# Scores, masks and maxima one unit further ahead, the keys' constant as a column, three DRAM sums in a fused attention and expert kernel

## The chip, the cores and the metric

The kernel runs on one core of one Trainium2 chip. The metric is the device time of one execution in microseconds (us), the median of several runs.

## The reference, cut to what matters

Two residual blocks over 16 sequences of 128 tokens with 256 features, all in fp32. The first is cross attention with 16 query heads, 4 key and value heads and 128 features a head:

```
q = rmsnorm(layernorm(x) @ Wq + bq) * qn_w          # per head
k = rmsnorm(ctx @ Wk + bk) * kn_w;  v = ctx @ Wv + bv
p = softmax(q @ k.T / sqrt(128) + mask)             # per sequence and head
x = x + (p @ v) @ Wo
```

The second is a mixture of experts. A router takes the 8 best of 64 (32 experts and 32 that do nothing) for each token; each real expert computes `silu(g) * u @ w_down` on its rows (at most 128), and each token gets the weighted sum of its experts' rows:

```
scores = softmax(layernorm(x) @ w_cls.T);  idx = top_k(scores + bias, 8)
w = 1.5 * scores[idx] / sum(scores[idx])
out = x + (1 + sum(w of the 32 that do nothing)) * sum_k w_k * expert[idx_k](layernorm(x))
```

## The kernel before, in words

**Stages.** First the weights are loaded and split into two fp16 parts. Then the attention runs in 64 units. A unit is one key head (NKV = 4) of one sequence: its four query heads, 128 queries against 128 keys each. Two sequences make a group of eight units (UPG). In the same slots the group before goes through residual, layer norm, router and row indices, and its rows are scattered into a DRAM table, 128 rows for each expert. Then come the 32 experts: each loads its 128 rows of the table, computes, and adds its 128 result rows into a DRAM accumulator by an indirect DMA with addition (L1075). Last, the accumulators are read, summed by DVE and stored.

**The slots.** Every engine runs the same list of slots `slot(i, r)` with U = 8 i + r. In slot U the engines work at different units: with AHEAD_S = 2, AHEAD_K = 5, AHEAD_Q = 6 (L53) the queries and the key/value projection are those of unit U+6 (L461, L496), the squares, norms and key transposes those of U+5 (L513 to L518, L591, L614 to L628), scores, masks, maxima, exponentials and reciprocals those of U+2 (L404, L914, L923, L635, L952), transposed probabilities and PV those of U (L393, L503), the output projection that of U-1 (L477). Slots 16 to 47 are a hardware loop over groups, the others are written out. There are slots with negative U ahead of unit 0 (fill) and slots past unit 57 in which parts fall away (drain).

**The order on each engine within a slot** is the order of the program. PE: transposes of the probabilities (L393), scores (L404), in r = 2 the transposes of the next group's inputs xT and cT (L413, L420), in r = 3 those of the router's rows, router products in r = 4 and r = 7, queries, output projection (in r = 2 and 3 the output projection first), key/value projection, PV, sums of squares (L515), key transpose (L518). DVE: oT_l (L890, low half of the attention output), the norm's arguments (L895 queries, L899 key), kT_l, four masks with scaling (L914, scores from PSUM into the buffer `prob`), pT_l (L884), the maximum (L923), q low parts (L939), kv_sb (L948), reciprocals of the sums (L952); between them, at points called side(0) to side(7), the residual, both layer norms, the router, and in r = 2 xT_l (L748) and cT_l (L753). ACT: k_sq with the sum of squares (L591), pT_h, in r = 2 xT_h and cT_h, qT_h, q_sq, v_h, the scaled key kn (L628, waits for the norm), four exponentials with their sums (L635, wait for the maximum), oT_h (L641), kT_h (L646). POOL (GpSimd): the power -1/2 of the norm's arguments (L1031), v_l (L1038), small powers for the layer norms, the scatters of the router's rows in r = 0 to 5 (3, 2, 3, 3, 3, 2 of 16; L1019), the normalisation of the probabilities (L1057).

There are two `prob` buffers; the masked scores, their exponentials and the normalised probabilities of a unit are all in the same one. Weights that are not needed at the start are split in slots of SPLIT_LATER, ACT's half after the exponentials, DVE's after the reciprocals.

**The sums.** Four DRAM accumulators. Number 0 holds the residual stream x and takes adds too, the others start as zeros. ACC_OF (L64) says which expert adds where; accumulator 0 has its last add at expert 20. The add of an expert waits for the add before it to the same accumulator to land (L1074). SP reads accumulator n once its adds have landed, in four pieces of 512 KB (L356 to L359); DVE adds accumulator n to accumulator 0 piece by piece (L988); SP stores each piece (L363).

Of the kernel before, what the change touches and what calls it, by code (L numbers as in the profile page):

```python
# [49 lines left out]
RK_MUL, RK_ADD = RK_C2 / (HD * Q_SCALE**2), RK_C2 * RMS_EPS  # L50


AHEAD_S, AHEAD_K, AHEAD_Q = 2, 5, 6  # L53
# [5 lines left out]
NACC = 4  # L59
# [4 lines left out]
ACC_OF = [(e + 1) % 3 for e in range(21)] + [1, 2, 3, 1, 2, 3, 1, 2, 3, 2, 3]  # L64
# [4 lines left out]
SPLIT_LATER = {-5: (3,), -4: (4,), -2: (5,), 0: (6,), 2: (7,), 4: (8,)}  # L69
# [4 lines left out]
def xattn_moe_program(nc, x, ctx_in, mask, Wq, bq, Wk, bk, Wv, bv, Wo, qn_w, kn_w, w_cls, bias, w_gu, w_dn, out):  # L74
# [3 lines left out]
    with ExitStack() as stack:  # L78
# [3 lines left out]
        def sem(name):  # L82
# [31 lines left out]
        ssk = sb("ssk", [P, 1])  # L114
# [5 lines left out]
        prob = [sb(f"prob{n}", [P, HPG, P]) for n in range(2)]  # L120
# [51 lines left out]
        ld_acc = [[sem(f"ld_acc{n}_{c}") for c in range(4)] for n in range(NACC)]  # L172
# [14 lines left out]
        kv_done, kv_copied, ssk_ready, rk_arg, norm_ready, kn_ready, vh_ready, v_split = (  # L187
            sem(n) for n in ("kv_done", "kv_copied", "ssk_ready", "rk_arg", "norm_ready", "kn_ready", "vh_ready", "v_split"))
# [64 lines left out]
        CH = 4  # L253
# [4 lines left out]
        def _(sp):  # L258
# [93 lines left out]

            for n in range(NACC):

                sp.wait_ge(y_done, -(-(n + 1) * B * H // EW))
                sp.wait_ge(added[n], 16 * ACC_OF.count(n))  # L356
                for c in range(CH):
                    t = slice(c * B // CH, (c + 1) * B // CH)
                    sp.dma_start(sums[n][:, t, :], acc_v[n][:, t, :]).then_inc(ld_acc[n][c], 16)  # L359
            for c in range(CH):  # L360
                t = slice(c * B // CH, (c + 1) * B // CH)
                sp.wait_ge(summed, c + 1)
                sp.dma_start(out_v[:, t, :], sums[0][:, t, :]).then_inc(out_stored, 16)  # L363
# [4 lines left out]
        def _(pe):  # L368
# [16 lines left out]
            def slot(i, r, has):  # L385
                U = i * UPG + r
                g, b = r // GS, r % GS
                if has(U, NU):
# [3 lines left out]
                    for h in range(HPG):  # L392
                        mm = pe.transpose(pT_ps[:, h * P:(h + 1) * P], prob[r % 2][:, h, :], ident[:, :])  # L393
# [12 lines left out]
                if r == 2 and has(i + 1, NG):  # L406
# [57 lines left out]
                if has(U + AHEAD_Q, NU) and r not in (2, 3):  # L464
# [16 lines left out]
                if has(U + AHEAD_Q, NU) and r in (2, 3):  # L481
# [87 lines left out]
        def _(act_e):  # L569
# [15 lines left out]
            def slot(i, r, has):  # L585
                U = i * UPG + r
                if has(U + AHEAD_K, NU):
# [3 lines left out]
                    act_e.activation(k_sq[:, :], kv_sb[rw % 2][:, 0:HD], ACT.Square,  # L591
                                     accum_out=ssk[:, :]).then_inc(ssk_ready, 1)
# [3 lines left out]
                if r == 2 and has(i + 1, NG):  # L596
# [10 lines left out]
                if has(U + AHEAD_K, NU):  # L607
# [14 lines left out]
                    act_e.copy(v_h[:, gw, bw, :], kv_sb[rw % 2][:, HD:2 * HD]).then_inc(vh_ready, 1)  # L622
                if has(U + AHEAD_K, NU):
# [4 lines left out]
                    act_e.activation(kn[rw % 2][:, :], kv_sb[rw % 2][:, 0:HD], ACT.Copy,  # L628
                                     scale=norm[:, (r + AHEAD_K - 1) % UPG, NF - 1:NF]).then_inc(kn_ready, 1)
# [44 lines left out]
        def _(dve):  # L674
# [32 lines left out]
            def slot(i, r, has):  # L707
                U = i * UPG + r
                def side(point):
# [35 lines left out]
                    if at == (2, 2) and has(i + 1, NG):  # L745
# [4 lines left out]
                    if at == (2, 3) and has(i + 1, NG):  # L750
# [156 lines left out]
                if has(U + AHEAD_S, NU):  # L907
# [4 lines left out]
                    for h in range(HPG):  # L912
                        c_q = norm[:, g2 * GS + h // 2, b2 * 2 + h % 2:b2 * 2 + h % 2 + 1]
                        ins = dve.scalar_tensor_tensor(prob[r % 2][:, h, :], s_ps[:, h * P:(h + 1) * P], c_q, mask_sb[:, :],  # L914
# [5 lines left out]
                if has(U + AHEAD_S, NU):  # L920

                    dve.wait_ge(s_masked, U + AHEAD_S + 1)
                    dve.tensor_reduce(nb[r % 2][:, :], prob[r % 2][:, :, :], X_AXIS, ALU.max, negate=True).then_inc(nb_ready, 1)  # L923
# [19 lines left out]
                if has(U + AHEAD_Q, NU):  # L943
# [4 lines left out]
                    dve.tensor_tensor(kv_sb[rw % 2][:, :], m0[:, 0:2 * HD], bkv[:, rw // GS, :, :].rearrange("p t d -> p (t d)"),  # L948
# [153 lines left out]
```

## Time and profile before

| | us |
|---|---|
| runs | 600.29, 596.36, 598.70 |
| median | 598.7 |
| the profiled execution, its time | 601.76 |
| its span in the profile | 599.3 |
| PE / DVE / ACT / POOL busy | 481.6 / 443.8 / 382.9 / 361.4 |
| slots of attention (first key/value to slot_idx of the last full group) | 21 to 448.7 |
| scatters of the last two groups on POOL | 449.5 to 494 |
| experts, first to last add issued | 506.4 to 579.1 |
| last DVE sum ends | 594.8 |

How to read it: PE is the matmul engine, DVE the vector engine, ACT the scalar engine, POOL is GpSimd, SP issues the DMAs. A row of the chain gives the start, the length and the work that everything after it waited for; "issue" in it is time in which the engine waited for nothing that the profile shows. "L914" is line 914. Busy shares are means over stages, so each stage is read by itself.

### The profile page before, as it was taken

To read this page: it belongs to the slowest core of one execution; us is meant where nothing else is said; L and a number is where in the kernel's file an instruction comes from. 1 tells how busy PE (TensorE), PEld (TensorE's weight loads), DVE (VectorE), ACT (ScalarE), POOL (GpSimd) and SP (SyncE) were. 2 spreads that over 40 slices of the span, in tenths; PEclk is the share of its full clock that TensorE was granted. 3 is DMA by queue.
4 is the path that set the end of the run, shared out by engine and by line. 5 is a ranking of instruction groups with operands and counts; after the bars stand their busy time and mean duration, and the time that the engine had idled before them with its cause. 6 is when DMAs were issued, how large, how long until landed. Compare 5 with 4: busy or idle time off the path is not lost.

```text
span 599.3 us, 13231 instructions
## 1 busy us (share of the span) xinstructions
PE 481.6 (80%) x4203; PEld 408.9 (68%) x4203; DVE 443.8 (74%) x1451; ACT 382.9 (64%) x1348; POOL 361.4 (60%) x385
## 2 busy tenths in 40 slices
PE   3689999999999999999999999999863008888600
PEld 2577888898898898789789878988642006666400
DVE  3678989989989988998998899799773202444336
ACT  3589888887888788798878879888631002333100
POOL 1244444444887679488768948867847671777520
PEclk9799999999999999999999999999986557999955
DMA  7900999100520150042010001002600003788889
GB/s 184 300 21 7 311 334 353 45 2 1 191 85 2 60 172 1 0 157 76 0 60 24 1 0 45 7 1 69 190 1 30 6 7 87 133 137 144 206 229 364
DMA packets 57583, 60.57 MB, mean 101 GB/s; under 512 B 7954, under 2 KB 52921, under 8 KB 57540
## 3 DMA queue, kind: packets, MB, share of 16 engines
q1 hardware_dynamic: 46788, 53.69, 28.5%
q0 software_dynamic: 10752, 6.35, 7.2%
q8 instruction: 22, 0.36, 0.2%
q14 instruction: 21, 0.17, 0.1%
HBM read 37.94 MB, written 38.88 MB: 128 GB/s over the span
## 4 chain that ended last, share of the span: by engine, by line
PE 21%; DVE 20%; POOL 17%; issue 15%; ACT 12%; DMA 12%; SPq 2%; DVEq 0%; POOLq 0%; ACTq 0%
POOL expert_rows L1019 11%; PE bank L371 11%; DMA token_sums<-q_parts 8%; ACT prob L635 6%; PE bank L477 4%; DVE prob L914 4%; POOL prob L1057 3%; PE bank L515 3%; POOL norm L1031 3%; DVE nb L923 2%; DVE oT_l L890 2%; DMA q_parts<-expert_rows 2%; DVE arena L988 1%; DVE pT_l L884 1%; DMA arena<-L_xattn_Wq 1%
## 5 line engine op out<-in xcount | busy, mean ns | idle before, releaser
L1019 POOL DMA_INDIRECT expert_rows<-sendbuf,slot_idx x112 | 113.3, 1012 | 37.0 <-issue 27.9
L635 ACT ACTIVATE prob<-prob,nb 128x128 f32<-128x128 f32 x256 | 99.5, 393 | 29.6 <-DVE nb L923 29.5
L1057 POOL TENSOR_TENSOR prob<-prob,rps 128x512 f32<-128x512 f32 x64 | 69.1, 1080 | 71.5 <-DVE rps L952 71.0
L1031 POOL TENSOR_TENSOR norm<-norm_arg,mhalf 128x5 f32<-128x5 f32 x65 | 77.1, 1185 | 44.7 <-DVE norm_arg L899 44.3
L371 PE MATMUL bank<-xT_h,arena 128*128 128x256 f16 x512 | 97.4, 278 | 0.5 <-DVE xT_l L748 0.4
L477 PE MATMUL bank<-wo_h,oT_h 128*128 128x256 f16 x256 | 70.3, 275 | 10.4 <-DVE oT_l L890 10.1
L515 PEld LDWEIGHTS bank<-ones,q_sq 128*128 128x128 f32 x512 | 67.6, 194 | 11.9 <-ACT q_sq L619 3.4
L1075 POOL DMA_INDIRECT token_sums<-q_parts x32 | 49.5, 1547 | 37.2 <-DVE q_parts L976 17.9
L914 DVE SCALAR_TENSOR_TENSOR prob<-bank,norm,mask_sb 128x128 f32<-128x128 f32 x256 | 71.4, 340 | 0.0
L371 PE MATMUL bank<-xT_l,arena 128*128 128x256 f16 x256 | 71.2, 278 | 0.0
L477 PE MATMUL bank<-wo_h,oT_l 128*128 128x256 f16 x256 | 70.1, 274 | 0.0
L477 PE MATMUL bank<-wo_l,oT_h 128*128 128x256 f16 x256 | 70.1, 274 | 0.0
L515 PE MATMUL bank<-ones,q_sq 128*128 128x1 f32 x512 | 61.8, 242 | 2.4 <-ACT q_sq L619 2.4
L965 DVE TENSOR_TENSOR prob<-prob,bank 128x128 f32<-128x128 f32 x32 | 9.2, 287 | 67.7 <-ACT prob L668 67.7
L371 PEld LDWEIGHTS bank<-xT_h,arena 128*128 128x128 f16 x512 | 51.5, 101 | 8.2 <-DVE xT_l L748 1.9
L939 DVE SCALAR_TENSOR_TENSOR q_parts<-bank,bq_s,q_parts 128x256 f16<-128x256 f32 x128 | 55.2, 471 | 2.2 <-ACT q_sq L619 2.2
L619 ACT ACTIVATE q_sq<-bank,bq_s 128x256 f32<-128x256 f32 x128 | 54.2, 486 | 0.0
L371 PE MATMUL bank<-kT_h,q_parts 128*128 128x128 f16 x512 | 54.0, 220 | 0.0
L614 ACT ACTIVATE q_parts<-bank,bq_s 128x256 f16<-128x256 f32 x128 | 53.2, 471 | 0.0
L890 DVE SCALAR_TENSOR_TENSOR oT_l<-bank,oT_h 128x512 f16<-128x512 f32 x64 | 43.9, 685 | 11.2 <-ACT oT_h L641 11.1
L371 PE MATMUL bank<-arena,cT_h 128*128 128x256 f16 x256 | 46.0, 275 | 7.0 <-DVE kv_sb L948 3.4
L664 ACT COPY q_sq<-bank 128x256 f32<-128x256 f32 x32 | 11.9, 372 | 59.4 <-PE bank L529 59.1
(146 smaller groups left out, 1320.9 us busy)
## 6 DMA issues: line engine op xcount, KB each, us to landing
arena<-token_sums SPq DMA_DIRECT2D x16, 512.0 KB, 6.5
token_sums<-zeros SPq DMA_DIRECT2D x3, 2048.0 KB, 8.0
expert_rows<-empty_row SPq DMA_DIRECT2D x1, 4624.0 KB, 20.0
q_parts<-expert_rows SPq DMA_DIRECT2D x32, 144.5 KB, 2.6
arena<-L_ffn_w_gate_up SPq DMA_DIRECT2D x2, 1792.0 KB, 15.4
arena<-L_ffn_w_gate_up SPq DMA_DIRECT2D x2, 1280.0 KB, 19.5
xg<-x SPq DMA_DIRECT2D x8, 256.0 KB, 3.4
cg<-ctx SPq DMA_DIRECT2D x8, 256.0 KB, 2.9
```

The lines of the kernel that those rows point to most:

```text
L371: mm = pe.matmul(out_ap, lhsT=w, rhs=m, start=(n == 0), stop=(n == len(terms) - 1))
L477: mm = pe.matmul(out_ps[:, b1 * H:(b1 + 1) * H], lhsT=o[:, h, :], rhs=w[:, g1 * HPG + h, :], start=(n == 0 and g1 == 0 and b1 == 0), stop= ...
L515: mm = pe.matmul(m1[:, col:col + 1], lhsT=q_sq[:, n, bb, :], rhs=ones[:, :], start=True, stop=True)
L614: ins = act_e.activation(qT_h[:, h, :], q_ps[rw % 2][:, n * GT:(n + 1) * GT], ACT.Identity, bias=bq_s[:, h:h + 1])
L619: ins = act_e.activation(q_sq[:, n, :, :].rearrange("p b t -> p (b t)"), q_ps[rw % 2][:, n * GT:(n + 1) * GT], ACT.Square, bias=bq_s[:, h: ...
L635: ins = act_e.activation(p_h, p_h, ACT.Exp, bias=nb[r % 2][:, h:h + 1], accum_out=psm[r % 2][:, h:h + 1])
L890: dve.scalar_tensor_tensor(oT_l[:, :, :].rearrange(flat), oT_ps[:, :], PV_DOWN, oT_h[:, :, :].rearrange(flat), ALU.mult, ALU.subtract).the ...
L914: ins = dve.scalar_tensor_tensor(prob[r % 2][:, h, :], s_ps[:, h * P:(h + 1) * P], c_q, mask_sb[:, :], ALU.mult, ALU.add)
L939: ins = dve.scalar_tensor_tensor(qT_l[:, h, :], q_ps[rw % 2][:, n * GT:(n + 1) * GT], bq_s[:, h:h + 1], qT_h[:, h, :], ALU.add, ALU.subtract)
L1019: pool.indirect_dma_start(out=table, out_offset=bass.IndirectOffsetOnAxis(ap=idx[:, bb, k:k + 1], axis=0), in_=rows[:, bb, :], in_offset=N ...
L1031: pool.tensor_tensor(norm[:, (r + AHEAD_K - 1) % UPG, :], norm_arg[:, :], mhalf[:, :], ALU.pow).then_inc(norm_ready, 1)
L1057: pool.tensor_tensor(prob[k][:, :, :], prob[k][:, :, :], rps[k][:, :].rearrange("p (h o) -> p h o", o=1).to_broadcast([P, HPG, P]), ALU.mu ...
```

## The change

- AHEAD_S, AHEAD_K and AHEAD_Q go from 2, 5, 6 to 3, 6, 7; a new AHEAD_X = 2 stands for exponentials, reciprocals and normalisation. So in slot U scores, masks and maximum are those of unit U+3, exponentials to normalisation those of U+2. `prob` has four buffers.
- With the longer lead the next group's queries begin in slot r = 1, so the input transposes, their copies on ACT and xT_l and cT_l on DVE go from r = 2 to r = 1. The router's work stays in its slots. There is one more slot at the start.
- The additive constant of the key's norm stands as a 129th column behind the keys (kv_sb has 2 x 129 columns). ACT's square with scale and sum then gives the norm's argument itself; DVE's L899 goes. POOL's power waits for DVE's L895 and for ACT's square.
- Three accumulators, expert e adds to number e % 3, and all are read at the end in the order 2, 0, 1, in eight pieces of 256 KB each. DVE adds 0 to 2, piece by piece, then 1.

```diff
-AHEAD_S, AHEAD_K, AHEAD_Q = 2, 5, 6
+RK_EPS_COLUMN = (RK_ADD / RK_MUL)**0.5
+AHEAD_X, AHEAD_S, AHEAD_K, AHEAD_Q = 2, 3, 6, 7
+NPROB = 4
...
-NACC = 4
+NACC = 3
...
-ACC_OF = [(e + 1) % 3 for e in range(21)] + [1, 2, 3, 1, 2, 3, 1, 2, 3, 2, 3]
+ACC_OF = [e % 3 for e in range(32)]
+READ_ORDER = (2, 0, 1)
...
-SPLIT_LATER = {-5: (3,), -4: (4,), -2: (5,), 0: (6,), 2: (7,), 4: (8,)}
+SPLIT_LATER = {-6: (3,), -5: (4,), -2: (5,), 0: (6,), 2: (7,), 4: (8,)}
...
-        kv_sb = [sb(f"kv_sb{n}", [P, 2 * HD]) for n in range(2)]
-        k_sq = sb("k_sq", [P, HD])
+        kv_sb = [sb(f"kv_sb{n}", [P, 2, HD + 1]) for n in range(2)]
+        k_sq = sb("k_sq", [P, HD + 1])
...
-        prob = [sb(f"prob{n}", [P, HPG, P]) for n in range(2)]
+        prob = [sb(f"prob{n}", [P, HPG, P]) for n in range(NPROB)]
...
-        CH = 4
+        CH = 8
...
-            for n in range(NACC):
-                sp.wait_ge(y_done, -(-(n + 1) * B * H // EW))
+            sp.wait_ge(y_done, -(-NACC * B * H // EW))
+            for n in READ_ORDER:
                 sp.wait_ge(added[n], 16 * ACC_OF.count(n))
...
-                if r == 2 and has(i + 1, NG):
+                if r == 1 and has(i + 1, NG):
                     pe.wait_ge(xn_ready, i + 2)
...
-                if has(U + AHEAD_Q, NU) and r not in (2, 3):
+                if has(U + AHEAD_Q, NU) and r not in (1, 3):
                     queries()
...
-                    act_e.activation(k_sq[:, :], kv_sb[rw % 2][:, 0:HD], ACT.Square,
-                                     accum_out=ssk[:, :]).then_inc(ssk_ready, 1)
+                    act_e.activation(k_sq[:, :], kv_sb[rw % 2][:, 0, :], ACT.Square, scale=RK_MUL**0.5,
+                                     accum_out=norm_arg[:, NF - 1:NF]).then_inc(ssk_ready, 1)
...
-                if r == 2 and has(i + 1, NG):
+                if r == 1 and has(i + 1, NG):
                     act_e.wait_ge(xT_done, i + 2)
...
-                if has(U + AHEAD_S, NU):
-                    act_e.wait_ge(nb_ready, U + AHEAD_S + 1)
+                if has(U + AHEAD_X, NU):
+                    act_e.wait_ge(nb_ready, U + AHEAD_X + 1)
                     for h in range(HPG):
-                        p_h = prob[r % 2][:, h, :]
+                        p_h = prob[(r + AHEAD_X) % NPROB][:, h, :]
...
-                    if at == (2, 2) and has(i + 1, NG):
+                    if at == (1, 2) and has(i + 1, NG):
                         dve.wait_ge(xTh_ready, i + 2)
...
-                    if at == (2, 3) and has(i + 1, NG):
+                    if at == (1, 3) and has(i + 1, NG):
                         dve.wait_ge(cTh_ready, i + 2)
...
-                if has(U + AHEAD_K, NU):
-                    dve.wait_ge(ssk_ready, U + AHEAD_K + 1)
-                    dve.tensor_scalar(norm_arg[:, NF - 1:NF], ssk[:, :], RK_MUL, RK_ADD, ALU.mult, ALU.add).then_inc(rk_arg, 1)
...
-                if has(U + AHEAD_S, NU):
-                    dve.wait_ge(exp_done, U + AHEAD_S + 1)
+                if has(U + AHEAD_X, NU):
+                    dve.wait_ge(exp_done, U + AHEAD_X + 1)
                     dve.reciprocal(rps[r % 2][:, :], psm[r % 2][:, :]).then_inc(rps_ready, 1)
...
-            for n in range(1, NACC):
-                for c in range(CH):
-                    t = slice(c * B // CH, (c + 1) * B // CH)
-                    dve.wait_ge(ld_acc[0][c], 16)
-                    dve.wait_ge(ld_acc[n][c], 16)
-                    if n > 1:
-                        dve.wait_ge(part_sum, (n - 2) * CH + c + 1)
-                    dve.tensor_tensor(sums[0][:, t, :], sums[0][:, t, :], sums[n][:, t, :],
-                                      ALU.add).then_inc(summed if n == NACC - 1 else part_sum, 1)
+            first, second, third = READ_ORDER
+            for c in range(CH):
+                t = slice(c * B // CH, (c + 1) * B // CH)
+                dve.wait_ge(ld_acc[first][c], 16)
+                dve.wait_ge(ld_acc[second][c], 16)
+                dve.tensor_tensor(sums[first][:, t, :], sums[first][:, t, :], sums[second][:, t, :], ALU.add).then_inc(part_sum, 1)
+            for c in range(CH):
+                t = slice(c * B // CH, (c + 1) * B // CH)
+                dve.wait_ge(part_sum, c + 1)
+                dve.wait_ge(ld_acc[third][c], 16)
+                dve.tensor_tensor(sums[first][:, t, :], sums[first][:, t, :], sums[third][:, t, :], ALU.add).then_inc(summed, 1)
...
-                    if has(U + AHEAD_K, NU):
-                        pool.wait_ge(rk_arg, U + AHEAD_K + 1)
-                    else:
-                        pool.wait_ge(rq_arg, U + AHEAD_K)
+                    if has(U + AHEAD_K - 1, NU):
+                        pool.wait_ge(rq_arg, U + AHEAD_K)
+                    if has(U + AHEAD_K, NU):
+                        pool.wait_ge(ssk_ready, U + AHEAD_K + 1)
```

## Rows read from the trace of the kernel before

**Rows 1.** The page's 40 slices of the span, PE's busy tenths.
```profile
PE   3689999999999999999999999999863008888600
```
**Rows 2.** The chain of waits, a group of slots: its shares; then start us, us, what.
```profile
by line: issue 18.7%; POOL expert_rows L1019 13.7%; PE bank L371 10.0%; ACT prob L635 8.2%; POOL prob L1057 5.7%; PE bank L477 5.3%; DVE prob L914 3.9%; POOL norm L1031 3.5%; PE bank L515 3.0%; DVE oT_l L890 2.9%; DVE nb L923 2.6%; PE bank 
...
204.04 0.44 PE bank L393 x4
...
256.41 0.44 PE bank L393 x4
...
262.39 0.44 PE bank L393 x4
```
**Rows 3.** Busy us of each engine in a stretch: slots r = 6 and 7.
```profile
289.00:303.00 14.00, 13.10 (x132) 10.99 (x131) 13.06 (x56) 11.29 (x43) 6.54 (x9) 1.00 0.00 0
```
The columns are the stretch, its length, then busy us (instructions) of PE, PEld (weight loads), DVE, ACT, POOL, then PE's granted clock, DMA share and GB/s.

**Rows 4.** Waits by pair of engines: us in total, times, longest.
```profile
ACT prob L635 <- DVE nb L923: 29.5, 34, 2.5
```
**Rows 5.** The chain of waits in the fill, slot 1.
```profile
54.24 0.68 DVE nb L923
...
54.94 1.65 ACT prob L635 x8
```
**Rows 6.** PE's instructions in order of time: key transposes of slots -2 and 3.
```profile
36.87 0.31 PE L518 MATMUL bank<-ident,kn 128*128 128x128 f32 x1
...
70.40 0.31 PE L518 MATMUL bank<-ident,kn 128*128 128x128 f32 x1
```
**Rows 7.** The chain of waits in the drain.
```profile
427.51 1.65 ACT prob L635 x8
...
437.88 1.66 ACT prob L635 x8
...
448.67 0.10 DVE slot_idx L871
```
**Rows 8.** POOL's instructions in order of time, the drain.
```profile
421.45 0.42 POOL L1038 TENSOR_TENSOR v_l<-kv_sb,v_h 128x128 f16<-128x128 f32 x1
...
427.33 1.20 POOL L1031 TENSOR_TENSOR norm<-norm_arg,mhalf 128x5 f32<-128x5 f32 x1
...
440.65 1.05 POOL L1057 TENSOR_TENSOR prob<-prob,rps 128x512 f32<-128x512 f32 x1
449.53 0.99 POOL L1019 DMA_INDIRECT expert_rows<-sendbuf,slot_idx  x1 [7.83 <-DVE slot_idx L871]
```
**Rows 9.** Instructions in order of time, last stage; brackets give the idle time before.
```profile
554.26 1.55 POOL L1075 DMA_INDIRECT token_sums<-q_parts  x1 [0.38 <-issue]
...
556.17 0.32 SPq L351 DMA_DIRECT2D q_parts<-expert_rows  x1
...
579.11 1.54 POOL L1075 DMA_INDIRECT token_sums<-q_parts  x1 [6.14 <-DMA token_sums<-q_parts]
...
586.03 8.79 DVE L988 TENSOR_TENSOR arena<-arena 128x1024 f32<-128x1024 f32 x7 [0.82 <-DMA arena<-token_sums]
```
**Rows 10.** Line L1075, the experts' adds: durations in ns, first and last start us.
```profile
L1075 POOL DMA_INDIRECT token_sums<-q_parts x32: 1537/1546/1578, 506.3 to 579.1; - x32
...
DMA to landing us min/median/max: 3.6/3.9/9.8
```
**Rows 11.** Stretches of the last stage, columns as in rows 3.
```profile
570.00:578.00 8.00, 0.00 (x0) 0.00 (x0) 2.80 (x3) 0.00 (x0) 1.99 (x2) 0.50 0.93 280
...
586.00:592.00 6.00, 0.00 (x0) 0.00 (x0) 5.83 (x5) 0.00 (x0) 0.00 (x0) 0.50 1.01 401
592.00:598.00 6.00, 0.00 (x0) 0.00 (x0) 2.75 (x3) 0.00 (x0) 0.00 (x0) 0.50 1.05 377
```
**Rows 12.** Groups of instructions by line: count, busy us, mean ns, idle us before.
```profile
L899 DVE TENSOR_SCALAR norm_arg<-ssk 128x1 f32<-128x1 f32 x64 | 9.2, 144 | 5.1 <-ACT k_sq L591 4.2
...
L748 DVE TENSOR_TENSOR xT_l<-bank,xT_h 128x512 f16<-128x512 f32 x8 | 5.5, 682 | 1.9 <-ACT xT_h L598 1.9
```
**Rows 13.** DMA issues: count, KB each, median us from issue to landing.
```profile
token_sums<-x SPq DMA_DIRECT2D x8, 256.0 KB, 2.4
```

More of the change, by code:

```diff
@@ L171, in xattn_moe_program @@
         ld_w, ld_wl, ld_xe = sem("ld_w"), sem("ld_wl"), [sem(f"ld_xe{n}") for n in range(NXE)]
-        ld_acc = [[sem(f"ld_acc{n}_{c}") for c in range(4)] for n in range(NACC)]
+        ld_acc = [[sem(f"ld_acc{n}_{c}") for c in range(8)] for n in range(NACC)]
         table_clear, sums_clear, x2_stored, rows_out = sem("table_clear"), sem("sums_clear"), sem("x2_stored"), sem("rows_out")
@@ L186, in xattn_moe_program @@
             sem(n) for n in ("q_done", "q_squared", "q_split", "sumsq_done", "rq_arg"))
-        kv_done, kv_copied, ssk_ready, rk_arg, norm_ready, kn_ready, vh_ready, v_split = (
-            sem(n) for n in ("kv_done", "kv_copied", "ssk_ready", "rk_arg", "norm_ready", "kn_ready", "vh_ready", "v_split"))
+        kv_done, kv_copied, ssk_ready, norm_ready, kn_ready, vh_ready, v_split = (
+            sem(n) for n in ("kv_done", "kv_copied", "ssk_ready", "norm_ready", "kn_ready", "vh_ready", "v_split"))
         kT_done, kTh_ready, kT_split = sem("kT_done"), sem("kTh_ready"), sem("kT_split")
@@ L362, in _ @@
                 sp.wait_ge(summed, c + 1)
-                sp.dma_start(out_v[:, t, :], sums[0][:, t, :]).then_inc(out_stored, 16)
+                sp.dma_start(out_v[:, t, :], sums[READ_ORDER[0]][:, t, :]).then_inc(out_stored, 16)
             sp.wait_ge(out_stored, 16 * CH)
@@ L392, in slot @@
                     for h in range(HPG):
-                        mm = pe.transpose(pT_ps[:, h * P:(h + 1) * P], prob[r % 2][:, h, :], ident[:, :])
+                        mm = pe.transpose(pT_ps[:, h * P:(h + 1) * P], prob[r % NPROB][:, h, :], ident[:, :])
                     mm.then_inc(pT_done, 1)
@@ L480, in slot @@
                     mm.then_inc(wo_done, 1)
-                if has(U + AHEAD_Q, NU) and r in (2, 3):
+                if has(U + AHEAD_Q, NU) and r in (1, 3):
                     queries()
@@ L621, in slot @@
                     ins.then_inc(q_squared, 1)
-                    act_e.copy(v_h[:, gw, bw, :], kv_sb[rw % 2][:, HD:2 * HD]).then_inc(vh_ready, 1)
+                    act_e.copy(v_h[:, gw, bw, :], kv_sb[rw % 2][:, 1, 0:HD]).then_inc(vh_ready, 1)
                 if has(U + AHEAD_K, NU):
@@ L1009, in _ @@
             pool.memset(norm_arg[:, :], 1.0)
+            for n in range(2):
+                pool.memset(kv_sb[n][:, :, HD:HD + 1], RK_EPS_COLUMN)
             pool.iota(iota1[:, :, :], pattern=[[0, GS], [CAP, E]], base=1, channel_multiplier=0,
@@ L1037, in slot @@
                     pool.wait_ge(vh_ready, W + 1)
-                    pool.tensor_tensor(v_l[:, gw, bw, :], kv_sb[rw % 2][:, HD:2 * HD], v_h[:, gw, bw, :],
+                    pool.tensor_tensor(v_l[:, gw, bw, :], kv_sb[rw % 2][:, 1, 0:HD], v_h[:, gw, bw, :],
                                        ALU.subtract).then_inc(v_split, 1)
@@ L1052, in slot @@
                     scatter(sendbuf, slot_idx, *SCATTERS[r])
-                if has(U + AHEAD_S, NU):
-                    k = r % 2
-                    wait_apart(pool, rps_ready, U + AHEAD_S + 1)
-                    pool.tensor_tensor(prob[k][:, :, :], prob[k][:, :, :],
+                if has(U + AHEAD_X, NU):
+                    k, n = r % 2, (r + AHEAD_X) % NPROB
+                    wait_apart(pool, rps_ready, U + AHEAD_X + 1)
+                    pool.tensor_tensor(prob[n][:, :, :], prob[n][:, :, :],
                                        rps[k][:, :].rearrange("p (h o) -> p h o", o=1).to_broadcast([P, HPG, P]),
```

11 lines of the change are left out of this document (5 added, 6 removed).

## The prediction

> **What bounds the kernel now.** I read the slices first, then stretches by stage, then the chain of waits in order of time, and only then single rows. The slices show PE at nine tenths or more from some 60 to 430 us, then a hole, the expert stage, and no PE at all in the last two slices [rows 1]. So three stages with different limits stand here: attention, experts (to 568 us) and the sum over the DRAM accumulators (to 599 us).
>
> In attention the chain gives PE's floor. From one unit's first transpose to the next, with PE never stopping, 262.39 - 256.41 = 5.98 us pass, and a group of eight slots takes 256.41 - 204.04 = 52.37 us [rows 2]. Eight floors are 47.8 us; twelve side transposes (0.44 per four, the same row) and the small routing matmuls (I estimate 0.6 in all) make 49.8, so some 2.5 us of a group is PE waiting. It waits in slots r = 6, 7 and 0, where DVE is busy 13.06 of 14.00 us [rows 3]. The group's chain closes in a ring: PE and ACT in r = 0 to 2, GpSimd's scatters from r = 2 to 5 (expert_rows and "issue" lead the chain of this group [rows 2]), ACT, then DVE with the routing in r = 6, 7, 0.
>
> The wait that the change aims at is ACT's exponential for DVE's maximum: 29.5 us in 34 waits [rows 4]. Such a sum is worth only what it does where it lies on the chain. There are two such places. In the fill, where the exponentials start at 54.94 directly behind the maximum [rows 5], the key transposes of slots -2 and 3 stand at 36.87 and 70.40: 6.7 us a slot against PE's 5.98 [rows 6]. In the drain, from 427.51 to 437.88, the same loop takes 5.2 us a slot, though PE has less than half of a slot's work left; it leads on to the last full group's row indices at 448.67 [rows 7]. GpSimd stood idle 7.83 us until those came and goes on scattering from 449.53 [rows 8].
>
> The last stage: expert 24's add to DRAM is issued at 554.26, expert 31's only at 579.11, after 6.14 us of waiting for an earlier add; DVE's last run of sums starts at 586.03 and takes 8.79 us [rows 9]. Adds land in 3.9 us, the slowest in 9.8 [rows 10]. The slow ones are those beside a 2 MB read of an accumulator whose adds ended early. With reads alone the DMA moved 401 GB/s, beside adds 280 [rows 11].
>
> **The change, part by part.** The durations are of one execution of 601.8 us (span 599.3, 2.5 outside it). That is 3 us over the median of 598.7; I take the differences worked out here off the median.
>
> *Fill.* One slot is added ahead (queries, keys and now scores, no exponential). In return the exponential of unit U+2 needs a maximum made one slot earlier. The loop left from slot to slot is norm on GpSimd 1.2 [rows 8], exponentials 1.65 [rows 5] and four small steps between, for which I allow 1.4: some 4.2 us, and 5.3 where DVE's share of a weight split joins (estimated at 1.1); both are under PE's 5.98. Slots -1 to 3 took 33.5 us [rows 6]. Now six slots follow on the same start (the old slot -2 without its exponentials becomes slot -3): slot -2 3.4, -1 4.8 (split), 0 4.5 (PE has less to do), 1 5.98 + 0.88 for the transposes of the next group, which come here from slot 2, then 5.98 twice: 31.5. Net -2. Ends: +1 (only half of the waits go) and -5 (all go, and the new slot hides under the weight loads).
>
> *Full groups.* Slots r = 1 to 5 are at PE's floor or on GpSimd, so an earlier exponential buys nothing: it still stands behind the scaled key, whose norm comes late from GpSimd. In r = 6, 7, 0 DVE's own stream is the limit; what leaves it is the key's argument, 144 ns apiece [rows 12] but half of that in a packed stream, and about 0.1 of waiting for exponentials in r = 6. Against that, splitting the next group's inputs moves from r = 2 to r = 1 (the longer lead needs it): eight transposes, two ACT copies (I estimate 0.6, from DVE's time for the shape) and two DVE subtractions of 0.68 [rows 12]. Slot r = 1 follows directly on the saturated DVE. Followed through the rows, xT_l comes 0.1 and cT_l 0.5 us after PE wants them, so r = 1 takes some 7.5 us where the floor with transposes is 6.9; r = 2 then has its 5.98, and GpSimd starts its scatter run there within 0.2 us of where it did. Gains of 0.3 and losses of 0.1 to 0.5 a group: I take 0 over six groups, with ends of -4 (a fourth of their 15 us of PE waiting goes) and +5 (0.8 a group, r = 1's loss kept whole).
>
> *The key's constant as a column.* DVE's 64 small operations go; counted above. ACT squares 129 columns instead of 128: nothing, and ACT idles at the norm anyway. The norm on GpSimd now waits for two signals, of DVE and of ACT. The ACT one comes first in its slot, the DVE one by half of 144 ns earlier than before. No row shows the second wait; between -0.07 and +0.1 a slot, and a loss counts only in GpSimd's run (four slots of a group): 0 taken, +2.4 in the worst case, inside the end above. Queued behind it are v_l, the scatters and the normalisation of probabilities; PE needs the last of these two slots later.
>
> *Drain.* The loop mask, maximum, exponential, oT_h, oT_l falls apart: scores end at slot 60 instead of 61. What is late next is GpSimd: its normalisations of units 61 and 62 end just as PE starts their transposes. But its run is shorter by a norm (1.20, that at 427.33) and a v_l (0.42, at 421.45), since keys end one slot earlier: -1.6. So its last normalisation ends at 440.65 + 1.05 - 1.6 = 440.1 [rows 8]; from there the last unit needs transposes 0.44, an ACT copy, a DVE subtraction, PV (I estimate 0.65), a copy and a subtraction: 3.6 to 4 us. That is 444, where this oT_l now stands right behind slot_idx, at about 448.8. I take slot_idx 4.5 us earlier; GpSimd takes all of it, as it was idle 7.83 us. Ends: -1.6 (GpSimd's share alone) and -6.
>
> *Sums.* Three accumulators in rotation; none is read before expert 29's add has landed. So adds run at the pace before the collisions, (554.26 - 506.3)/24 = 2.0 us [rows 9, 10]. Expert 29's is issued at about 564, lands at 568; reads start then, data some 1.7 later (an estimate: a 256 KB store has landed 2.4 us after its issue [rows 13]). Three reads and the output are 8.39 MB. At 385 GB/s, between the 401 of reads alone and the 377 that held while stores ran [rows 11], that is 21.8 us; with 0.7 for the last completion the end is 592.2: -7. Expert 30's add is out ahead of the reads. Expert 31's, issued at about 567.8, flies beside them; at 9.8 us it lands at 577.6, before two sums are read (581), so the third read joins without a gap. DVE's sixteen half-size sums go under the reads. SP's 24 issues are 8 us at the 0.32 of a row load [rows 9], 12 at half as much again, spread over 22. Ends: -1 (rival 2) and -9. The zero fill of one accumulator goes too, at a time when nothing waits for DMA: 0.
>
> A rule of the Trainium skill speaks against the smaller pieces (256 KB instead of 512): DMA: Bandwidth & Descriptors, section Bandwidth, wants 1 MiB and more for three quarters of peak, and the fit on the same page, 2.0 us plus bytes over 436 GB/s, gives 163 GB/s at 512 KB and 100 GB/s at 256 KB. By that sum the stage would take 84 us. The trace disagrees wherever four pieces are in flight: 401 GB/s with 512 KB pieces. No row here has eight pieces of 256 KB in flight.
>
> Sum: -2 + 0 - 4.5 - 7 = -13.5; 598.7 - 13.5 = 585.2, said as 585.
>
> **Rivals.**
> 1. *The full groups gain too.* For: 2.5 us of PE waiting in each of six groups, and ACT's many waits for the maximum. Against: DVE is saturated where PE waits. Two thirds of the 15 gone, with the rest as forecast: 598.7 - 13.5 - 10 = 575.
> 2. *The last add starves.* Expert 31's add waits for both reads instead of one: 4.19 MB at 280 GB/s are 15 us, so it lands at some 586, and 4.2 MB of the third read and the output follow bare: end at about 598. The sums give -1: 591. For: adds beside one read took up to 9.8 instead of 3.9 us. Against: expert 31's add alone stands beside reads now. The same page's section Queues, rings and completion order has each engine take turns between queues packet by packet; by that rule the add is slowed, but not starved, which would leave my sum; 9.8 against 3.9 us agrees only in part.
> 3. *Slot r = 1 tips the ring* (the slower side). If the split of inputs there lies serial, with PE's 0.9, DVE's 1.4 and ACT's 1.0 uncovered, and r = 2 gives nothing back because GpSimd's run starts later by as much, a group costs 3.3 us more: six full groups +20, less 13.5: 605. It decides from 2.3 us a group upward. For: DVE is full in r = 0, directly ahead. Against: r = 2 bore the same load with PE losing 0.1, and ACT gains air.
> 4. *Pieces that don't overlap:* with 100 GB/s the sums take 84 us instead of some 22, 62 us more than forecast: 647.
>
> **How the numbers follow.** Chances: forecast 0.66 (own range 579 to 590), rival 1 0.10, rival 2 0.14, rival 3 0.08, rival 4 0.02. About 1% (6 us) is what a measurement of this kernel can tell from no change. Faster by over 1% (below 592.7): nearly all of the forecast, rival 1, and over half of rival 2, 0.84. Within: 0.10, the rest of rival 2 and the milder part of rival 3. Slower: 0.06, the rest of rivals 3 and 4. The range is 577 to 594: it takes in rival 2 and reaches to near rival 1 and leaves out rivals 3 and 4.
>
> **What would show it.** Right: the exponentials' wait for the maximum nearly gone; slots 2 and 3 near 6 us; a group still at 52 to 52.5 us; slot_idx of the last full group some 6.5 us earlier than 448.67 (fill and drain); no add slower than 5 us but the last; the first accumulator read at 568 less the shift, and the end 24 us behind it. Wrong: a group at 50 or at 55 us; a bare third read; a fill that ends no earlier than now.

## The result, and the profile after

| | before | after |
|---|---|---|
| median of five runs, us | 599.24 | 593.06 |
| all runs | 596.36 to 601.34 | 591.85 to 594.29 |
| ratio | | 0.990, 95% interval 0.9875 to 0.9929 |
| profiled execution, span | 599.3 | 592.4 |

The change makes the kernel 6.2 us faster, 1.0%, where 13.5 us were forecast. The two spans differ by 6.9 us. To see where these lie, I cut both traces at the same five events and set the terms of the forecast beside the differences (us):

| stretch | before | after | difference | forecast |
|---|---|---|---|---|
| start to the first key transpose | 25.17 | 24.31 | -0.9 | 0 |
| fill: to the first probability transpose of slot 8 | 69.33 | 74.31 | **+5.0** | **-2** |
| slots 8 to 55 | 311.12 | 308.97 | -2.2 | 0 |
| drain: slot 56 to slot_idx of the last full group | 42.97 | 38.20 | -4.8 | -4.5 |
| to the first add of an expert | 57.77 | 58.03 | +0.3 | 0 |
| first add to the end | 92.96 | 88.57 | **-4.4** | **-7** |
| sum | | | -6.9 | -13.5 |

So the fill with its start came out 6 us worse than forecast, the last stage gave 4.4 of 7, and the full groups, costed at nothing, gained 2.2. The cause of the first shows in the stretches of both traces. The kernel before, three stretches and their sum (columns as in [rows 3]):

```profile
25.17:94.50 69.33, 65.30 (x594) 56.91 (x595) 57.59 (x165) 60.40 (x211) 29.62 (x36) 0.95 0.62 186
94.50:405.62 311.12, 305.63 (x2936) 268.91 (x2935) 285.80 (x981) 261.03 (x953) 215.50 (x235) 1.00 0.18 57
405.62:448.67 43.05, 35.50 (x305) 27.54 (x304) 35.35 (x126) 28.09 (x101) 30.07 (x31) 0.96 0.30 91
25.17:448.67 423.50, 406.44 (x3832) 353.37 (x3832) 378.75 (x1270) 349.52 (x1262) 275.19 (x301) 0.99 0.26 81
```

The same in the changed kernel:

```profile
24.31:98.62 74.31, 71.32 (x633) 62.19 (x634) 62.29 (x168) 62.88 (x220) 32.00 (x38) 0.92 0.69 204
98.62:407.59 308.97, 304.17 (x2935) 268.97 (x2935) 284.33 (x937) 264.96 (x954) 214.06 (x235) 1.00 0.14 43
407.59:445.88 38.29, 30.27 (x266) 23.10 (x265) 32.76 (x109) 25.01 (x88) 28.53 (x29) 1.00 0.33 101
24.31:445.88 421.57, 405.76 (x3832) 354.26 (x3832) 379.38 (x1211) 352.86 (x1262) 274.59 (x301) 0.99 0.25 77
```

Read the first number in brackets, PE's matmuls. Both kernels do 3832 between these events. The slot ahead carries 39 of them from the drain (305 to 266) into the fill (594 to 633), and with them 5.2 us of PE's busy time out of the drain. PE waits for 4.0 us of the fill before and 3.0 after (length less busy), 5.5 and 4.8 in the middle, 7.6 and 8.0 in the drain: 1.3 us less in all. The 4.0 us are less room than the 5.2 us that these 39 matmuls took in the drain.

The fill of this execution has a second share. The stretch of the changed kernel at the lower clock level behind the first keys:

```profile
23.09:33.33 10.24, 10.24 (x50) 8.18 (x51) 6.94 (x19) 7.25 (x21) 3.62 (x6) 0.50 0.55 174
```

PE is busy without a break in it, at 1.2 GHz (0.50), and did only 50 matmuls. In the kernel before the same level held from 21.98 to 28.81, 3.4 us less. Both have one more such stretch of 3.4 us later in the fill, from 42.46 before and from 46.99 after.

The waits of ACT, longest first, no longer hold the pair of [rows 4]: exponentials wait for no maximum any more.

```profile
ACT q_sq L666 <- PE bank L531: 57.7, 30, 34.2
ACT kn L630 <- POOL norm L1034: 22.1, 28, 1.3
ACT oT_h L643 <- PE bank L373: 19.8, 29, 2.7
```

The last of these pairs before:

```profile
ACT oT_h L641 <- PE bank L371: 7.1, 3, 4.1
```

The 29.5 us of ACT's waiting for the maximum went, and PE's own waiting fell by 1.3: for the most part PE's work had covered it. In its place ACT waits more for PE (at the PV product 19.8 us instead of 7.1).

The chain of waits in slot r = 1 of a full group, to hold against the step "xT_l comes 0.1 and cT_l 0.5 us after PE wants them":

```profile
261.13 0.67 DVE xT_l L750
261.81 0.60 DVE pT_l L886
262.40 0.59 DVE nb L922
263.00 0.61 DVE cT_l L755
263.65 1.48 PE bank L373 x9
...
266.08 0.44 PE bank L395 x4
```

PE's key/value projection (263.65) starts right behind cT_l, which stands behind three DVE operations in order. The slots r = 0 to 7 of this group take 6.46, 7.36, 5.98, 6.43, 6.88, 5.98, 6.06, 7.02 us, 52.2 in all. Before they took 6.58, 5.98, 6.97, 6.43, 6.88, 5.98, 6.45, 7.10: r = 1 pays 1.4, r = 2 gives back 1.0, r = 6, 7 and 0 another 0.6.

The last stage: adds on POOL and reads on SP in order of time, then its stretches.

```profile
561.95 1.55 POOL L1078 DMA_INDIRECT token_sums<-q_parts  x1 [0.30 <-issue]
563.80 1.55 POOL L1078 DMA_INDIRECT token_sums<-q_parts  x1 [0.30 <-issue]
565.66 1.55 POOL L1078 DMA_INDIRECT token_sums<-q_parts  x1 [0.30 <-issue]
...
565.86 11.94 SPq L361 DMA_DIRECT2D arena<-token_sums  x24
582.77 5.13 SPq L365 DMA_DIRECT2D out<-arena  x8
```
```profile
565.86:568.50 2.64, 0.00 (x0) 0.00 (x0) 0.00 (x0) 0.00 (x0) 1.34 (x1) 0.50 0.88 154
568.50:571.50 3.00, 0.00 (x0) 0.00 (x0) 0.00 (x0) 0.00 (x0) 0.00 (x0) 0.50 0.96 235
571.50:582.50 11.00, 0.00 (x0) 0.00 (x0) 5.86 (x9) 0.00 (x0) 0.00 (x0) 0.50 1.06 393
582.50:590.00 7.50, 0.00 (x0) 0.00 (x0) 4.94 (x8) 0.00 (x0) 0.00 (x0) 0.50 1.07 384
590.00:592.40 2.40, 0.00 (x0) 0.00 (x0) 0.00 (x0) 0.00 (x0) 0.00 (x0) 0.50 0.41 143
```

The adds run to the end at 1.86 us, where one waited 6.14 us before [rows 9]. The reads start 62.0 us behind the first add and the end comes 26.5 us after that. The DMA engines are full for 18.5 us at 384 to 393 GB/s, but in the first 5.6 us, beside the last adds, they move 154 and 235.

### The profile page after: what moved, and what is told of

Its sections match the earlier page's. It is cut to its first block, busy times and chain, and to the rows that moved or that the text cites. A ratio compares the mean times of both kernels' runs of the same rounds, so it can differ in the third digit from the quotient of the medians.

```text
span 592.4 us, 13232 instructions
## 1 busy us (share of the span) xinstructions
PE 482.2 (81%) x4203; PEld 410.6 (69%) x4203; DVE 439.3 (74%) x1391; ACT 386.3 (65%) x1348; POOL 361.0 (61%) x387
## 4 chain that ended last, share of the span: by engine, by line
PE 30%; DVE 21%; POOL 14%; issue 14%; DMA 10%; ACT 7%; SPq 2%; DVEq 1%; POOLq 0%
PE bank L373 16%; POOL expert_rows L1022 9%; PE bank L479 5%; DMA token_sums<-q_parts 5%; PE bank L517 4%; DVE prob L913 3%; ACT prob L637 3%; POOL prob L1060 3%; DVE oT_l L892 2%; POOL norm L1034 2%; DVE nb L922 2%; DMA q_parts<-expert_rows 2%; PE bank L395 2%; DVE q_parts L938 1%; DVE pT_l L886 1%
## 5 line engine op out<-in xcount | busy, mean ns | idle before, releaser
L373 PE MATMUL bank<-xT_h,arena 128*128 128x256 f16 x512 | 99.9, 283 | 0.5 <-DVE xT_l L750 0.5
L373 PE MATMUL bank<-xT_l,arena 128*128 128x256 f16 x256 | 72.4, 283 | 0.0
L373 PEld LDWEIGHTS bank<-xT_h,arena 128*128 128x128 f16 x512 | 52.3, 102 | 8.3 <-DVE xT_l L750 0.8
L637 ACT ACTIVATION_READ_ACCUMULATOR prob<-prob,nb 128x1 f32 x256 | 51.2, 200 | 0.0
## 6 DMA issues: line engine op xcount, KB each, us to landing
arena<-L_ffn_w_gate_up SPq DMA_DIRECT2D x2, 1280.0 KB, 19.8
```

The source lines that it names most:

```text
L373: mm = pe.matmul(out_ap, lhsT=w, rhs=m, start=(n == 0), stop=(n == len(terms) - 1))
L637: ins = act_e.activation(p_h, p_h, ACT.Exp, bias=nb[r % 2][:, h:h + 1], accum_out=psm[r % 2][:, h:h + 1])
```

## The experiments

Twelve runs, in three sets of four, each set on a chip of its own; ratios are to the kernel before, measured on the same chip in turn with it. "Slot 8" is its first probability transpose.

**The three sums alone.** The kernel before with this part of the change and nothing else:

```diff
-NACC = 4
+NACC = 3
...
-ACC_OF = [(e + 1) % 3 for e in range(21)] + [1, 2, 3, 1, 2, 3, 1, 2, 3, 2, 3]
+ACC_OF = [e % 3 for e in range(32)]
+READ_ORDER = (2, 0, 1)
...
-        CH = 4
+        CH = 8
...
```

> The kernel before with the three DRAM sums alone (rotation, read order, eight pieces). If the parts add up and the sums are worth what the two traces show between the first add and the end (92.8 us before, 88.6 after), this gives -4.2 us: about 595. If the forecast's -7 was right for this part and the look-ahead took some of it back, it gives 592. If the parts of the change need each other, it gives 598 or more. In the trace, first read some 62 us and end some 88.6 us behind the first add.

Measured: 595.93 us, ratio 0.995 (0.9923 to 0.9981). The first read stands 61.6 us and the end 88.6 us behind the first add. -7 us would have been a ratio of 0.988, which the interval excludes. The last stage itself was oversized; no other part took anything from it.

**The look-ahead and the column, without the sums.** The changed kernel with the four sums of before (the diff above turned round).

> The changed kernel with the four sums of before, so the look-ahead and the key's column alone. Theory 'moved work' (the slot ahead carries some 39 matmuls, 5 us of PE, from the drain into the fill, and only PE's idle time can be saved): -2.8 us, about 596.4; fill to slot 8 ends 4 us later, drain is 4.8 us shorter. Theory of the forecast (the fill is bound by the loop, so the added slot hides): -6.5, about 592.7, with a fill that ends 2 us earlier.

Measured: 596.41 us, 0.995 (0.9918 to 0.998). Fill 73.0, slots 8 to 55 308.8, drain 38.3 us; slot_idx 3.5 us earlier than before. The two halves multiply to 0.990, the whole: the parts add up, and the fill's loss belongs to the look-ahead.

**The key's column alone.**

```diff
-                    dve.wait_ge(ssk_ready, U + AHEAD_K + 1)
-                    dve.tensor_scalar(norm_arg[:, NF - 1:NF], ssk[:, :], RK_MUL, RK_ADD, ALU.mult, ALU.add).then_inc(rk_arg, 1)
...
```

> The kernel before with the key's constant as a column alone: 64 small VectorE operations less, one wait more on GpSimd. If VectorE's stream sets slots 6, 7 and 0, a group is 0.1 to 0.3 us shorter: -0.6 to -2 us, about 598, and a group takes some 52.2 us. If GpSimd's wait for two signals costs as much, or the operations were hidden, 599.2 with 52.37 us a group.

Measured: 596.76 us, 0.995 (0.9911 to 0.998). Fill 68.73 instead of 69.33, slots 8 to 55 310.08 instead of 311.12, a full group 52.28 instead of 52.37, slot_idx 2.1 us earlier. I had costed this at nothing. The kernel with the three sums alone, whose attention is that of before, takes 310.90 for slots 8 to 55, so about 1 us there is the column's. Its slot 8 stands at 93.09, with the column alone at 93.52, before at 94.50: the rest of the 2.1 us is no more than two profiles of the same attention differ. The second wait on POOL costs nothing that shows.

**Neither: column and sums, without the look-ahead.**

> The kernel before with the key's column and the three sums, without the look-ahead. Theory 'moved work' (the look-ahead takes 5 us of PE from the drain and puts them into the fill, and saves only PE's idle time): within 1.5 us of the changed kernel, 593 to 594.5, ratio 0.988 to 0.992; fill 4 us shorter and drain 4.7 us longer than there. Theory of the forecast (fill and drain gain 6.5 us by the look-ahead): 599 or more, ratio 1.0.

Measured: 593.56 us, 0.992 (0.9894 to 0.9947), against 593.06 and 0.9893 (0.9857 to 0.9929) for the changed kernel in the second set. Its stretches, as above:

```profile
24.33:93.05 68.72, 65.37 (x594) 56.84 (x595) 56.57 (x153) 60.60 (x211) 29.77 (x36) 0.98 0.63 188
93.05:403.14 310.09, 304.61 (x2935) 269.09 (x2935) 282.09 (x933) 260.30 (x952) 214.89 (x235) 1.00 0.16 50
403.14:446.03 42.89, 35.09 (x305) 27.34 (x304) 35.05 (x122) 27.88 (x101) 30.04 (x31) 0.96 0.30 91
```

**The changed kernel once more**, as a mark for its neighbours.

> The changed kernel once more, as the mark for the three beside it: 593.1 us, ratio 0.990. Its fill says how much the clock varies from run to run: 10.24 us at half level behind the first key and slot 8 at 98.6, or 6.83 us and slot 8 about 1.3 us earlier.

Measured: 593.06 us, 0.9893 (0.9857 to 0.9929).

```profile
24.13:97.18 73.05, 67.86 (x633) 59.08 (x634) 61.83 (x168) 62.99 (x220) 31.95 (x38) 1.00 0.70 214
97.18:406.00 308.82, 304.02 (x2936) 269.13 (x2936) 284.42 (x937) 264.96 (x954) 213.76 (x235) 1.00 0.13 41
406.00:444.29 38.29, 30.25 (x266) 23.10 (x265) 32.59 (x109) 24.91 (x88) 28.61 (x29) 1.00 0.33 101
```

Against the kernel without look-ahead: fill +4.3, middle -1.3, drain -4.6, in all -1.5. In the times the look-ahead is worth 0.5 us by the medians and 1.6 by the ratios, whose intervals overlap: no run sets it apart from no gain. The forecast had given it 6.5 (fill and drain). And the fill is 1.3 us shorter than in the first profile of the same kernel, with 3.5 us less of PE's busy time for the same 633 matmuls: the clock's share, which changes from run to run. (The 1.00 of this fill's row is too high by its start: matmuls of 256 columns take 0.42 us each up to 27.36 and 0.27 from 27.98 on, so the lower level ended near 28 here and at 33.33 there.) The Trainium skill (TensorE: Matmul & The Clock Gate, Part 1) says of the slow matmuls at a kernel's start that their number changes from run to run of the same kernel. The two profiles here agree, with 71.32 and 67.86 us for the same work.

**A warm fill.** 66 matmuls of the identity, whose result nothing reads, where PE waits for weights and keys up to 23 us:

```diff
+            def idle_work(n):
+                for _ in range(n):
+                    pe.transpose(oT_ps[:, 0:P], ident[:, :], ident[:, :])
+            idle_work(14)
...
+                        idle_work(14)
                         columns()
...
+                    if isinstance(W, int) and W < 2:
+                        idle_work((12, 18)[W])
...
+                    if isinstance(W, int) and W == 0:
+                        idle_work(8)
```

> The changed kernel with 66 matmuls more of the identity by itself into a bank that nothing reads before slot 0, put where TensorE waits for weights and keys up to 23 us. Theory 'clock': the 10.24 us at half clock from 23.09 to 33.33 lie where TensorE is busy without a break, so they cost up to 5 us; with TensorE kept busy until 23 us the granted clock stays at full level there, the first probability transposes stand at 43 to 45 us instead of 46.96, and the time is 589 to 591. Rival 'streams': the weight splits on ScalarE and VectorE set these slots, the clock may rise but slot 0 comes less than 0.7 us earlier, time 592.5 to 593.5; or the added matmuls themselves delay the first slots: 594 or more.

Measured: 591.91 us, 0.988 (0.9835 to 0.9924). The stretch that was at half clock:

```profile
23.09:33.33 10.24, 9.30 (x86) 8.12 (x86) 8.32 (x25) 7.95 (x25) 4.06 (x6) 1.00 0.53 170
```

86 matmuls instead of 50 in the same 10.24 us, at full level. The first probability transposes stand at 44.59, slot 8 at 96.26: 2.4 us earlier than in the first profile of the changed kernel, 0.9 than in the second. So the clock is a real cost of the fill, but of the 4.8 us of PE time (71.32 in the fill of the first profile, 66.55 here) half comes through, all of it ahead of slot 0: slots 0 and 1 take 6.3 and 8.6 us there, 5.3 and 9.6 here. The time is above the 589 to 591 that I gave it, and its ratio can't be told from the changed kernel's.

**Earlier weight splits.**

```diff
-SPLIT_LATER = {-6: (3,), -5: (4,), -2: (5,), 0: (6,), 2: (7,), 4: (8,)}
+SPLIT_LATER = {-6: (3,), -5: (4,), -4: (5,), -3: (6,), -2: (7,), 4: (8,)}
```

> The changed kernel with three weight splits of the output projection moved up, from slots -2, 0 and 2 to slots -4, -3 and -2, where PE is busy without a break. Theory 'streams' (in slots -1, 1 and 3 PE idles 3.0 us because ScalarE's and VectorE's streams are full of splits): slots -1 to 3 together 2 to 3 us shorter than the changed kernel's 32.9, time 590 to 591.5. Rival: the idle time there belongs to the loop through the maximum or to the next group's inputs and stays, or shows up in slots -4 to -2: 592.5 to 594.

Measured: 590.91 us, 0.987 (0.9843 to 0.9899). Slots -1 to 3 take 30.8 us, 2.1 less, but 0.7 of it comes back in slot -2, which takes 4.3 instead of 3.6. PE waits for 1.0 us in slots 0 to 7, in the second profile of the changed kernel for 3.4, so the splits do set those slots. The fill is 72.3 us, 0.8 less than in that second profile, though the lower clock level lasts until 29.25 here and ended near 28 there. By its ratio this kernel, too, can't be told from the changed one.

**Both.** The same two edits together.

> The changed kernel with both the added matmuls ahead of 23 us and the earlier weight splits. If clock and streams are two separate costs of the fill, both gains add: 2.4 us (slot 0 at 44.6) and 2 to 3 us, time 588 to 589.5. If with a full clock ScalarE and VectorE set slots -4 to -2, the splits there give back what they save: 591 to 592.

Measured: 589.91 us, 0.986 (0.9828 to 0.9891), between the two cases; fill 71.7, slot 8 at 95.6. Slot 0 stands at 46.2, not 44.6: the splits take back part of what the clock gave. It is the fastest version tried, 9 us below the kernel before as timed beside it; against the changed kernel the intervals still touch.

**Scores alone ahead.** Keys and queries back to their old lead:

```diff
-AHEAD_X, AHEAD_S, AHEAD_K, AHEAD_Q = 2, 3, 6, 7
+AHEAD_X, AHEAD_S, AHEAD_K, AHEAD_Q = 2, 3, 5, 6
```

with the splits and the input transposes (r = 2) as before.

> The changed kernel with keys and queries as far ahead as before (5 and 6) and only scores, masks and maxima one unit further ahead. Theory 'moved work': only the 12 score matmuls of a unit (some 0.7 us) move from drain to fill, so slot 8 stands some 3 us earlier than in the changed kernel (about 95.3) and the drain takes some 3 us longer (about 41); what is saved is PE's idle time, so the time is within 1.5 us of 593. Rival: the look-ahead of keys and queries is needed, since masks then wait for norms made in the same slot: a group takes 53 us or more and the time is 598 or more.

Measured: 630.65 us, 1.052 (1.0479 to 1.0555). The waits from 200 to 400 us:

```profile
POOL prob L1060 <- DVE rps L951: 35.7, 17, 4.5
DVE prob L913 <- POOL norm L1034: 29.3, 14, 3.4
```

DVE's masks wait for norms that POOL makes in the same slot, 14 times for 2.1 us. Scores can go ahead only together with keys and queries; the 39 matmuls are the price of it. That rival was right in kind and too mild in size.

**Two sums instead of three.** `NACC = 2`, `e % 2`, one pass of DVE.

> The changed kernel with two accumulators instead of three: 6.3 MB instead of 8.4 at the end, and each add waits for the one two before it. Theory 'bytes' (the DMA engines are full from 571 to 590 us and set the last stage): from the first read to the end 21 to 22 us instead of 26.5, adds at 2.05 us instead of 1.86 to 2.0, some 1.7 us more over 31: in sum -3 to -4 us, about 589.5. Rival 'latency or VectorE' (waits ahead of the first sum and the 16 sums set it): the sums fall to 8, so -5 or more too, but the DMA engines show gaps; or adds that wait for each other take 2.3 us or more each: 596 or more.

Measured: 601.70 us, 1.003 (0.9995 to 1.0057). From first read to end 20.75 us, as bytes have it (6.3 MB at 384 GB/s are 16.4, and the rest of the stage stays): -5.8. But the adds go in pairs, two at POOL's pace and then a wait for the landing of the add before to the same accumulator:

```profile
500.91 1.58 POOL L1073 DMA_INDIRECT token_sums<-q_parts  x1 [12.13 <-DVE q_parts L975]
...
562.12 1.55 POOL L1073 DMA_INDIRECT token_sums<-q_parts  x1 [0.30 <-issue]
565.04 1.55 POOL L1073 DMA_INDIRECT token_sums<-q_parts  x1 [1.37 <-DMA token_sums<-q_parts]
566.89 1.55 POOL L1073 DMA_INDIRECT token_sums<-q_parts  x1 [0.30 <-issue]
...
576.05 1.54 POOL L1073 DMA_INDIRECT token_sums<-q_parts  x1 [0.43 <-issue]
```

576.05 - 500.91 = 75.1 us for 31 of them, 2.4 each, 13 us more. Three accumulators are what keeps adds at POOL's own pace.

**Four pieces instead of eight.** `CH = 4` in the changed kernel.

> The changed kernel with four pieces of 512 KB instead of eight of 256 KB for each sum. If the DMA engines' bytes set the last stage, piece size changes it by less than 0.7 us: 592.5 to 593.7. If SyncE's 24 issues or the small pieces hold the stage up, 590 to 591.5. If the small pieces are what lets sums and stores overlap, +1.5 to +3: 594.5 to 596, with the last store issued later behind the last piece.

Measured: 592.92 us, 0.987 (0.9833 to 0.9912), and 26.6 us from first read to end, as with eight. The size of the pieces decides nothing that shows here. The Trainium skill (DMA: Bandwidth & Descriptors, Bandwidth) wants 1 MiB and more for three quarters of peak. With 256 KB pieces, several in flight, the changed kernel moved 393 GB/s from 571.5 to 582.5, and the measurement decides.

**Reads held back.** The first read waits for all adds:

```diff
+            for n in range(NACC):
+                sp.wait_ge(added[n], 16 * ACC_OF.count(n))
             for n in READ_ORDER:
```

> The changed kernel with the first accumulator's read held back until every add has landed, some 3.7 us later. If the last stage is long because adds and reads share the DMA engines for its first 5 us, reads alone run at 400 GB/s and from the first read to the end pass 24 to 24.7 us instead of 26.5: the time is 1.5 to 2.2 us longer, about 595. If something else makes it long (VectorE's sums, latency), it stays at 26.5 and the time is 3.7 us longer, about 597.

Measured: 595.95 us, 0.995 (0.9931 to 0.9973). The first read comes 65.7 us behind the first add, and the end 25.3 us later.

```profile
566.89:568.50 1.61, 0.00 (x0) 0.00 (x0) 0.00 (x0) 0.00 (x0) 0.00 (x0) 0.50 0.42 90
568.50:570.00 1.50, 0.00 (x0) 0.00 (x0) 0.00 (x0) 0.00 (x0) 0.00 (x0) 0.50 0.91 296
570.00:582.00 12.00, 0.00 (x0) 0.00 (x0) 5.53 (x9) 0.00 (x0) 0.00 (x0) 0.50 1.01 359
582.00:590.00 8.00, 0.00 (x0) 0.00 (x0) 5.28 (x8) 0.00 (x0) 0.00 (x0) 0.50 1.07 385
590.00:592.30 2.30, 0.00 (x0) 0.00 (x0) 0.00 (x0) 0.00 (x0) 0.00 (x0) 0.50 0.51 178
```

Between the two theories: adds beside reads cost at least 1.2 us of the stage (eight profiles with these sums and early reads took 26.5 to 27.8 us), and 25.3 us remain with reads alone. To start reads early is right all the same: holding them back gave a ratio of 0.9952 against 0.9893, with intervals that just part.

## Why the prediction was right and wrong

**Fill: wrong, and the largest miss.** The step that failed is "Now six slots follow on the same start ... 31.5". It took the slots' 6.7 us for a loop's length and PE's 5.98 as the floor below it, so that breaking the loop would pay for the added slot. The six slots of the changed kernel (38.11 to 74.55) took 3.59, 5.10, 6.34, 8.58, 5.98 and 6.85 us, 36.4 in all; slots 0 and 1, given 4.5 and 6.9, make most of the miss. PE alone was busy for 33.5 us of them, more than the 31.5 that I gave the slots altogether, and in the five of before [rows 6] for 29.7 of 33.5, so at most 3.8 us could go. The loop was not what made the slots long. Slots 0 to 7 of the kernel before, of the one without look-ahead, of the changed kernel twice, and with earlier splits:

```profile
42.70:94.50 51.80, 49.57 (x461) 43.49 (x461) 44.34 (x128) 46.40 (x165) 21.62 (x26) 0.97 0.74 220
41.57:93.05 51.48, 49.60 (x461) 43.43 (x461) 43.85 (x120) 46.59 (x165) 21.75 (x26) 0.97 0.74 219
46.96:98.62 51.66, 49.77 (x461) 43.73 (x461) 44.98 (x121) 46.24 (x165) 22.38 (x26) 0.97 0.89 262
45.52:97.18 51.66, 48.29 (x461) 42.32 (x461) 44.88 (x121) 46.25 (x165) 22.34 (x26) 1.00 0.89 272
47.70:96.68 48.98, 47.95 (x461) 42.40 (x461) 42.28 (x119) 44.36 (x163) 22.38 (x26) 1.00 0.89 263
```

With the loop broken they are as long as before, and 1.5 us less of PE's work at the full clock level did not shorten them; only moving the weight splits did. So the added slot is paid in full ahead of slot 0, and nothing comes back behind it: of the 4.3 us that the look-ahead costs in the fill, 4.15 lie there (17.24 us to slot 0 without it, 21.39 with it, with the lower clock level until about 28 in both). In the changed kernel's first profile the start was not the same either: the key transpose of slot -3 stands at 38.11, not at 36.87 [rows 6]. The upper end of +1 was too low by 3 to 4 us, as it still let half of the waits go.

**Drain: right, with small misses that cancel.** -4.8 against -4.5. The loop through the maximum [rows 7] is gone from the chain of waits, and POOL, forecast as what is late next, stands in its place (the changed kernel):

```profile
434.43 0.97 POOL expert_rows L1022
...
435.71 0.99 POOL expert_rows L1022
...
436.72 1.07 POOL prob L1060
...
437.83 0.67 PE bank L395 x4
```

PE's waits for POOL's normalisation in the drain, before and after:

```profile
PE bank L393 <- POOL prob L1057: 0.6, 1, 0.6
...
PE bank L395 <- POOL prob L1060: 3.1, 3, 1.9
```

PE's waits at the end of the loop, for oT_l, fell from 4.4 to 2.2 us. Against the start of the drain POOL's last normalisation ends 2.4 us earlier, where 1.6 was forecast, and from there to the oT_l behind slot_idx 4.7 us pass, where 3.6 to 4 was; that these two cancel is luck. What the forecast left out is the other side: PE's busy time in the drain fell by 5.2 us and its waiting not at all (7.6 to 8.0 us), and the work that left here arrived in the fill, where PE has no room for it. The two terms were one transfer with two signs, and I had counted only the half with the gain. So slot_idx came only 2.8 us earlier, where the sign for right was 6.5.

**Full groups: the shape right, the net off.** r = 1 took 7.36 (forecast 7.5) and r = 2 5.98, rival 3 did not come. The 2.2 us are half the column's (-1.0, from the run with it alone), half the look-ahead's (-1.3 against the run without it), most of which lies in the third group: it takes 50.8 us, where without the look-ahead it takes 51.9 and before 52.3. The ends of -4 and +5 held.

**The column: mis-sized.** Costed at nothing; by itself it measured 0.995, and 1.0 us in slots 8 to 55 of the traces. DVE's 64 operations were 144 ns apiece in mean [rows 12], 9.2 us in all, and some 1 us of these was on the path there. The 3 us of the ratio are more than that, with an interval from 1 to 5.

**Sums: mechanism right, size off.** Adds at 1.86 us to the end, first read at 62.0 us behind the first add (forecast 61.7), no bare third read, DVE's sums without a gap, the slowest add landed in 7.2 us: rival 2 did not come. The Trainium skill has each DMA engine take turns between queues, packet by packet (DMA: Bandwidth & Descriptors, Queues, rings and completion order). The trace agrees: the add beside the reads was slowed from 3.9 to 7.2 us, and not starved. The mis-sized term is "data some 1.7 later ... 21.8 us; with 0.7": 24.2 forecast, 26.5 measured. At least 1.2 of the difference are the adds beside the reads, as the run with held-back reads shows; the rest stays with 25.3 us, where some 1.1 lie in a slower start (359 GB/s for 12 us) and in a last store that lands 2.3 us after the DMA engines ran full. Which of these two it is was not tried.

**Rival 4** was excluded by the first profile and by the run with 512 KB pieces.

What stays open: how much of the 1.3 us between two fills of the same kernel is the clock alone, as level and start of it differ from run to run; whether the look-ahead gains anything in the time; and whether the two edits of the fill, alone or together, are faster than the changed kernel, where intervals overlap.

## What to carry to other kernels

Deepening this software pipeline moved work from its end to its start: what the drain gave, the fill took. Before pricing a fill or a drain by its slot lengths, take the busy time of the bounding engine in that stretch, write the moved work into both ends, and ask whether the loop that you break is what sets those slots. A long wait in the table of waits (29.5 us here) is worth what it costs the bounding engine (1.3 us here), and a small operation on an engine that is saturated just there was worth about as much (1.0 us).

## What the runs showed of the hardware that I had not expected

- The granted clock in the fill differs between two profiles of one kernel, at the lower level until 33.33 and from 46.99 to 50.40 in one, until about 28 in the other: the 633 matmuls took PE 71.32 and 67.86 us. PE had waited for weights and keys before 23 us in both. With matmuls of the identity in these waits it stood at full level from 23.09 to 33.33.
- An add takes 3.9 us to land, twice POOL's own 1.86. Three accumulators in turn cover that; with two the adds slow to 2.4 us each, more than the 1.95 that 3.9 us for two would give.
- 256 KB or 512 KB pieces, 24 or 12 reads: 26.5 and 26.6 us from first read to end.
